# A graph attention layer with layer norm: the last group's epilogue in two halves, and its stores on three queues

### What does this kernel compute?

```python
Wh = x @ W
e = leaky_relu((Wh @ a[:128])[:, None] + (Wh @ a[128:])[None, :], 0.2)
mask = (adj > 0) | eye(N)
alpha = softmax(where(mask, e, -9e15), axis=1)
h = alpha @ Wh
y = x + h
out = (y - mean(y)) / sqrt(var(y) + 1e-5)      # per row
```

### Which lines change?

- The last five column tiles (`LAST = PR`) are worked in two passes: all five products of the first bank, then those of the second bank; the turning of the first bank's four tiles stands behind two products of the second pass.
- The epilogue of the last group has two parts, four of the eight output tiles each. Every step takes a part `p` and works on its tiles alone; the last part has the number `NG`.
- In the second part ScalarE scales two of the four tiles, VectorE the other two.
- The last group's stores are 64 KB each (a quadrant of one half): quadrants 0 and 1 on SyncE's queue, 2 on GpSimd's, 3 on ScalarE's.

The diff, without the branch for a wide range of scores, and without slices of the small tiles that follow the same pattern:

```diff
+    LAST = PR
+        PARTS = NG + 1
+        def tiles_of(p):
+            if p < NG - 1:
+                return range(G)
+            return range((p - NG + 1) * K, (p - NG + 2) * K)
+        def group_of(p):
+            return min(p, NG - 1)
...
 # SyncE
-            sp.wait_ge(o_out, 16 * Q * NG)
+            for h in range(H):
+                sp.wait_ge(o_ready, NG + 2 * h)
+                for b in range(2):
+                    sp.dma_start(out_rows[:, NG - 1, b, h, :],
+                                 o_sb[quadrant(b), h * K:(h + 1) * K, :].rearrange("p k d -> p (k d)")
+                                 ).then_inc(o_last, 16)
+            sp.wait_ge(o_out, O_ALL)
+            sp.wait_ge(o_last, O_LAST)
...
 # GpSimd
-                store(g)
+                if g < NG - 1:
+                    store(g)
+            for h in range(H):
+                pool.wait_ge(o_ready, NG + 2 * h)
+                pool.dma_start(out_rows[:, NG - 1, 2, h, :],
+                               o_sb[quadrant(2), h * K:(h + 1) * K, :].rearrange("p k d -> p (k d)")
+                               ).then_inc(o_out, 16)
...
 # ScalarE
             take_sums(NG - 1)
             std_of(NG - 1)
-            normalise(NG - 1)
+            normalise(NG - 1, tiles_of(NG - 1)).then_inc(o_ready, 1)
+            act.wait_ge(o_ready, NG)
+            act.dma_start(out_rows[:, NG - 1, 3, 0, :],
+                          o_sb[quadrant(3), 0:K, :].rearrange("p k d -> p (k d)")).then_inc(o_last, 16)
+            std_of(NG)
+            normalise(NG, tiles_of(NG)[:K // 2]).then_inc(o_ready, 1)
+            act.wait_ge(o_ready, NG + 2)
+            act.dma_start(out_rows[:, NG - 1, 3, 1, :],
+                          o_sb[quadrant(3), K:G, :].rearrange("p k d -> p (k d)")).then_inc(o_last, 16)
...
 # VectorE
-            clear_denominators(NG - 1)
...
-            shifts(NG - 1)
+            for p in range(NG - 1, PARTS):
+                clear_denominators(p)
+                invert_denominators(p)
+                add_residual(p)
+                row_stats(p)
+                row_variances(p)
+                invert_std(p)
+                shifts(p)
+            dve.wait_ge(rstd_ready, PARTS)
+            dve.wait_ge(o_out, (NG - 1) * (16 * Q))
+            for a in tiles_of(NG)[K // 2:]:
+                last = nc.vector.tensor_scalar(o_sb[:, a, :], y[:, a, :], rstd[:, a:a + 1], shift[:, a:a + 1],
+                                               ALU.mult, ALU.add)
+            last.then_inc(o_ready, 1)
...
 # TensorE
-            for n in range(NG * RT):
+            for n in range(NG * RT - LAST):
                 aggregate(n)
                 if n // RT > 0 and n % RT == 10:
                     turn_sums(n // RT - 1)
-            turn_sums(NG - 1)
+            for n in range(NG * RT - LAST, NG * RT):
+                pe.wait_ge(pt_ready, n + 1)
+                aggregate_first(n)
+            for n in range(NG * RT - LAST, NG * RT):
+                aggregate_second(n)
+                if n == NG * RT - LAST + 1:
+                    turn_sums(NG - 1)
+            turn_sums(NG)
```

More of the change, by code:

```diff
@@ L206, in gat_resnorm_kernel @@
         o_out = sem("o_out")
+        o_last = sem("o_last")
         diag_in = sem("diag_in")
@@ L231, in gat_resnorm_kernel @@
         SLOTS = NG * NC * H
+        O_ALL = 16 * (Q * (NG - 1) + H)
+        O_LAST = 16 * H * (Q - 1)
+        PARTS = NG + 1
[5 more added lines that the diff above has]
+            return min(p, NG - 1)
         def load_adj(queue, s, quadrants):
@@ L387, in take_sums, with std_of, normalise @@
                 nc.scalar.copy(ht[:, HF:GR], acc[g % 2][:, 1, :]).then_inc(ht_ready, 1)
[L389 to L397, removed]
+            def std_of(p):
+                tiles = slice(tiles_of(p)[0], tiles_of(p)[-1] + 1)
+                act.wait_ge(var_ready, p + 1)
+                nc.scalar.activation(std[:, tiles], mv[:, tiles, 1], ACT.Sqrt, bias=eps_sb[:, :]).then_inc(std_ready, 1)
+            def normalise(p, tiles):
+                act.wait_ge(rstd_ready, p + 1)
+                if p > 0:
+                    act.wait_ge(o_out, group_of(p) * (16 * Q))
+                for a in tiles:
                     last = nc.scalar.activation(o_sb[:, a, :], y[:, a, :], ACT.Identity, bias=shift[:, a:a + 1],
                                                 scale=rstd[:, a:a + 1])
-                last.then_inc(o_ready, 1)
+                return last
             for s in range(2, SLOTS):
@@ L409, in _ @@
                 elif g > 0 and at == 13:
-                    normalise(g - 1)
+                    normalise(g - 1, range(G)).then_inc(o_ready, 1)
             take_sums(NG - 1)
             std_of(NG - 1)
-            normalise(NG - 1)
+            normalise(NG - 1, tiles_of(NG - 1)).then_inc(o_ready, 1)
[7 more added lines that the diff above has]
+                          o_sb[quadrant(3), K:G, :].rearrange("p k d -> p (k d)")).then_inc(o_last, 16)
             act.wait_ge(wide_ready, 1)
@@ L514, in numerators, with clear_denominators, invert_denominators, add_residual @@
                                                ).then_inc(pt_ready, 1)
-            def clear_denominators(g):
-                dve.wait_ge(turned_ready, (g + 1) * (G // 2))
-                nc.vector.tensor_scalar(den.rearrange("p (b u) -> p b u", u=2), turned_tiles[:, :, :, D], TINY, None,
-                                        ALU.max).then_inc(den_ready, 1)
[L521 to L527, removed]
+            def clear_denominators(p):
+                tiles = tiles_of(p)
+                dve.wait_ge(turned_ready, group_of(p) * (G // 2) + (tiles[-1] + 1) // 2)
+                nc.vector.tensor_scalar(den[:, tiles[0]:tiles[-1] + 1].rearrange("p (b u) -> p b u", u=2),
+                                        turned_tiles[:, tiles[0] // 2:(tiles[-1] + 1) // 2, :, D], TINY, None,
+                                        ALU.max).then_inc(den_ready, 1)
+            def invert_denominators(p):
+                tiles = slice(tiles_of(p)[0], tiles_of(p)[-1] + 1)
+                dve.wait_ge(den_ready, p + 1)
+                nc.vector.reciprocal(rden[:, tiles], den[:, tiles]).then_inc(rden_ready, 1)
+            def add_residual(p):
+                g = group_of(p)
+                dve.wait_ge(rden_ready, p + 1)
+                if p > 0:
                     dve.wait_ge(o_ready, g)
-                for a in range(G):
+                for a in tiles_of(p):
                     last = nc.vector.scalar_tensor_tensor(out=y[:, a, :], in0=turned_tiles[:, a // 2, a % 2, 0:D],
@@ L533, in add_residual, with row_stats, row_variances, invert_std @@
                 last.then_inc(y_ready, 1)
-            def row_stats(g):
-                dve.wait_ge(y_ready, g + 1)
-                for a in range(G):
+            def row_stats(p):
+                dve.wait_ge(y_ready, p + 1)
+                for a in tiles_of(p):
                     last = nc.vector.bn_stats(stats[:, a, :], y[:, a, :])
                 last.then_inc(stats_ready, 1)
-            def row_variances(g):
-                dve.wait_ge(stats_ready, g + 1)
-                for a in range(G):
+            def row_variances(p):
+                dve.wait_ge(stats_ready, p + 1)
+                for a in tiles_of(p):
                     last = nc.vector.bn_aggr(mv[:, a, :], stats[:, a, :])
                 last.then_inc(var_ready, 1)
[L547 to L555, removed]
+            def invert_std(p):
+                tiles = slice(tiles_of(p)[0], tiles_of(p)[-1] + 1)
+                dve.wait_ge(std_ready, p + 1)
+                nc.vector.reciprocal(rstd[:, tiles], std[:, tiles]).then_inc(inv_ready, 1)
+            def shifts(p):
+                tiles = slice(tiles_of(p)[0], tiles_of(p)[-1] + 1)
+                dve.wait_ge(inv_ready, p + 1)
+                dve.wait_ge(var_ready, p + 1)
+                nc.vector.scalar_tensor_tensor(out=shift[:, tiles], in0=mv[:, tiles, 0], scalar=-1.0,
+                                               in1=rstd[:, tiles], op0=ALU.mult, op1=ALU.mult).then_inc(rstd_ready, 1)
             transpose_mask(0)
@@ L653, in _ @@
             with dve.If(is_wide > 0):
-                dve.wait_ge(o_out, 16 * Q * NG)
+                dve.wait_ge(o_out, O_ALL)
+                dve.wait_ge(o_last, O_LAST)
                 dve.wait_ge(diag_in, 16 * Q * G)
@@ L727, in aggregate, with aggregate_first @@
                 pe.wait_ge(pt_ready, n + 1)
+                aggregate_first(n)
+                aggregate_second(n)
+            def aggregate_first(n):
+                g, t = n // RT, n % RT
                 first = nc.tensor.matmul(acc[g % 2][:, 0, :], whv[:, t, 0:D], pt[:, n % PR, 0:HF],
@@ L731, in aggregate, with aggregate_second, turn_sums @@
                     first.then_inc(acc_ready, 1)
+            def aggregate_second(n):
+                g, t = n // RT, n % RT
                 nc.tensor.matmul(acc[g % 2][:, 1, :], whv[:, t, 0:D], pt[:, n % PR, HF:GR],
```

(3 more changed lines are left out.)

### What did one profiled run look like?

The page is one execution under the profiler, slowest core; times in us unless marked ns, Lnnn a source line. Parts: engine busy times, 40 slices in busy tenths (PEclk is TensorE's granted clock), DMA queues, the critical chain, the costliest instruction groups (busy, mean ns, idle before and its releaser), DMA issues.

```text
span 974.3 us, 7089 instructions
## 1 busy us (share of the span) xinstructions
PE 925.7 (95%) x2380; PEld 430.2 (44%) x2380; DVE 844.6 (87%) x936; ACT 506.9 (52%) x238; POOL 54.5 (6%) x73
## 2 busy tenths in 40 slices
PE   2859999999999999999999999999999999999992
PEld 2823444444444444444444444444444444444441
DVE  1589989999888998889988998889988999889982
ACT  1565554547455465627554575545645565554501
POOL 2082000000000000000000000000000000000000
PEclk9979999999999999999999999999999999999997
DMA  9999999999999999999999999999999999999300
GB/s 234 239 316 351 348 347 325 318 279 310 335 327 296 262 352 307 333 291 255 353 334 321 263 318 331 330 289 279 342 317 320 279 290 339 310 298 280 101 0 25
DMA packets 275690, 281.14 MB, mean 289 GB/s; under 512 B 9648, under 2 KB 271920, under 8 KB 275648
## 3 DMA queue, kind: packets, MB, share of 16 engines
q1 hardware_dynamic: 136448, 136.33, 50.1%
q10 hardware_dynamic: 136240, 135.35, 50.1%
q0 software_dynamic: 2960, 8.95, 2.7%
HBM read 276.37 MB, written 4.23 MB: 288 GB/s over the span
## 4 chain that ended last, share of the span: by engine, by line
PE 91%; DVE 3%; DMA 3%; issue 2%; ACT 1%; POOL 0%; POOLq 0%; ACTq 0%; DVEq 0%
PE acc L728 44%; PE acc L732 44%; DMA adj_sb<-in_adj_dram 2%; DVE pt L512 2%; PE turned L746 1%; DMA x_sb<-in_x_dram 1%; PE turned L684 0%; ACT mask_sb L357 0%; PE turned L694 0%; DVE mask_t L491 0%; DVE mask_t L484 0%; ACT o_sb L398 0%; DVE y L530 0%; PE acc L694 0%; DVE stats L538 0%
## 5 line engine op out<-in xcount | busy, mean ns | idle before, releaser
L512 DVE SCALAR_TENSOR_TENSOR pt<-rho,q,mask_t 128x1024 f32<-128x1024 f32 x512 | 641.9, 1284 | 72.9 <-PE acc L732 71.9
L357 ACT ACTIVATE mask_sb<-adj_sb 128x4096 uint8<-128x4096 int32 x128 | 458.8, 3612 | 367.2 <-DVE mask_t L484 332.4
L728 PE MATMUL acc<-pt,whv 128*128 128x512 f32 x1024 | 524.9, 594 | 11.5 <-DVE pt L512 11.3
L732 PE MATMUL acc<-pt,whv 128*128 128x512 f32 x1024 | 523.5, 593 | 0.0
L728 PEld LDWEIGHTS acc<-pt,whv 128*128 128x128 f32 x1024 | 193.3, 190 | 256.7 <-issue 240.8
L732 PEld LDWEIGHTS acc<-pt,whv 128*128 128x128 f32 x1024 | 194.9, 190 | 245.5 <-issue 245.5
L484 DVE STREAM_TRANSPOSE mask_t<-mask_sb 128x1024 uint32<-128x1024 uint32 x128 | 158.2, 1236 | 5.7 <-ACT mask_sb L357 5.7
L323 POOL DMA_DIRECT2D out_dram<-o_sb x32 | 17.1, 539 | 596.4 <-ACT o_sb L398 596.2
L398 ACT ACTIVATE o_sb<-y,shift,rstd 128x128 f32<-128x128 f32 x64 | 25.5, 479 | 7.0 <-issue 5.6
L385 ACT COPY ht<-acc 128x512 f32<-128x512 f32 x8 | 4.7, 583 | 46.9 <-PE acc L728 37.5
L303 POOL TENSOR_TENSOR whv<-whv,v 128x512 f32<-128x512 f32 x16 | 25.7, 1644 | 7.2 <-issue 7.2
(11 more groups left out here) (57 smaller groups left out, 85.0 us busy)
## 6 DMA issues: line engine op xcount, KB each, us to landing
adj_sb<-in_adj_dram SPq DMA_DIRECT2D x256, 512.0 KB, 13.2
adj_sb<-in_adj_dram ACTq DMA_DIRECT2D x256, 512.0 KB, 13.6
out_dram<-o_sb POOLq DMA_DIRECT2D x32, 128.0 KB, 5.6
rho<-rho_dram POOLq DMA_DIRECT2D x7, 512.0 KB, 7.4
x_sb<-in_x_dram SPq DMA_DIRECT2D x16, 128.0 KB, 6.2
x_sb<-in_x_dram POOLq DMA_DIRECT2D x8, 128.0 KB, 8.8
x_sb<-in_x_dram ACTq DMA_DIRECT2D x8, 128.0 KB, 6.5
w_sb<-in_L_gnn_W_dram ACTq DMA_DIRECT2D x1, 64.0 KB, 2.8
```

What stands on the lines that cost most here:

```text
L357: nc.scalar.activation(words, bits, ACT.Relu, scale=MASK_SCALE).then_inc(mask_ready, 1)
L512: nc.vector.scalar_tensor_tensor(out=pt[:, n % PR, :], in0=rho[:, g % 2, :], scalar=q[:, t:t + 1], in1=mask_bytes[w % MT][:, :, k], op0=AL ...
L728: first = nc.tensor.matmul(acc[g % 2][:, 0, :], whv[:, t, 0:D], pt[:, n % PR, 0:HF], start=t == 0, stop=t == RT - 1)
L732: nc.tensor.matmul(acc[g % 2][:, 1, :], whv[:, t, 0:D], pt[:, n % PR, HF:GR], start=t == 0, stop=t == RT - 1).then_inc(pt_used, 1)
```

### What were the times without the change?

| what | value |
|---|---|
| median of three runs | 974.71 us |
| the profiled execution's own time | 976.06 us |
| its span in the trace | 974.3 us |
| TensorE matmuls busy | 925.7 us, 95% of the span |
| VectorE busy | 844.6 us, 87% |
| ScalarE busy | 506.9 us, 52% |
| granted TensorE clock, mean | 0.986 of full speed |
| one copy of a bank to `ht` | 583 ns |
| one scaling of a 128 x 128 tile on ScalarE | 479 ns (mean of all 64) |
| one store of a group's quadrant | 128 KB |

### What was expected?

TensorE was taken to set the pace until the end, then one chain of turning, vector steps, scaling and stores. Scaling 4.0 us earlier plus 1.4 us from stores, 5.4 us less, gave 969.4 us, range 968.4 to 971.0.

### What happened to the run time?

Change in run time: -0.42%.

The changed kernel takes 971.25 us (median of six runs, 970.35 to 971.76), the kernel before 975.03 us in its six runs (974.47 to 976.74). The ratio of the executions' times is 0.9958, 95% interval 0.9946 to 0.9971: about 4.1 us less (2.8 to 5.3); the medians lie 3.78 us apart. The profiled execution took 971.76 us with a span of 970.0 us, against 976.06 and 974.3 us before.

What follows compares the result with a forecast made beforehand.

Steps and rivals of the forecast that it cites:

- 1.4 us for the stores: Kernel's end: with one or two stores per queue, the last starts 0.5 us after the scaling, not 1.9; 1.4 us less.
- The last five tiles bank by bank cost no wait: TensorE's last column tiles: their numerators are nearly all there when TensorE reaches them, so bank order should cost no wait.
- The scaling ends 4.0 us earlier: Last group's epilogue: the scaling ends at about 962.1 us instead of 966.1, 4.0 us less.
- copy and turns: After the second bank's last product: a copy of 0.6 us and four turns of 1.0 us, 1.6 us together.
- The steps from the denominators to the scaling's start: Second half's vector steps, denominators to shifts: about 3.5 us for four tiles, estimated from 5.8 us for eight.
- The scaling itself: Second half's scaling, two tiles on each of two engines: falls from 3.18 us to some 0.8 us.
- Landing stays near 2.5 us: Last stores, from issue to arrival: landing stays near 2.5 us after the change.
- The feared slow landing: Stores on the two load queues land 13 us after issue, giving about 979 us; chance of a slower kernel 0.02.

### Why was the prediction right, and where its sum was too large?

The main cause: the last half of the epilogue is shorter, and the first half runs while TensorE is still multiplying. VectorE's first step on the last group's sums moved from 10.72 to 7.10 us after the start of the fifth-last tile, and the scaling, which had ended 19.66 us after it, ends after 16.09 us. That is 3.57 us of the 4.60 us by which the stretch from that tile to the end became shorter; the stores give the other 1.03 us.

The prediction added 4.0 us for the earlier end of the scaling and 1.4 us for the stores, 5.4 us in all, and gave 969.4 us, at most 971.0 (974.71 less 5.4 is 969.3). The measured ratio makes 970.6 us of those 974.71, near the upper end of the range; the median of the changed kernel's six runs, 971.25 us, lies 0.25 us above it, beside 975.03 us for six runs of the kernel before. The mechanism was as forecast; the sum was too large, by 0.8 us against the tail and by 1.3 us against the ratio.

**The share of each part.** In steps from the kernel before: with only the stores spread over three queues the stretch is 27.09 us instead of 27.87 (0.78 less); halves and the scaling on two engines on top of that make it 25.00 (2.09 less, of which 0.26 lie behind the scaling, where the last stores now carry 64 KB each instead of 128); the bank order on top of both makes it 23.27 (1.73 less). The parts are not independent. The bank order alone, with the epilogue in one piece, costs 0.71 us, since the last turn ends later and all vector steps wait for it. Halves without the bank order bring the two halves behind one another on VectorE. Together they fill part of the 9.23 us in which VectorE had stood idle, waiting for the turned sums: 5.62 us of idle are left before its first step. Halves and divided scaling were not run apart. In the trace of the changed kernel four tiles on ScalarE took 1.65 us and two took 0.88, so an estimate for the dividing is 0.8 us of the 2.09.

These shares come from one profiled execution of each kernel. The scaling's end repeats to 0.01 us where the work ahead of it is the same (19.66 and 19.67 us; 16.09 and 16.09). From the scaling's end to the span's end, the same four stores in a row on GpSimd's queue took 8.06, 8.21 and 8.28 us in three executions, so the stores' terms are good to about 0.2 us.

**"The last five tiles bank by bank cost no wait": right.** The numerators were ahead of TensorE. Counted from the fifth-last tile's start, the first four turns ended at 7.06 us and the second bank's products at 9.66 us; the forecast had 7.07 and 9.67.

**"The scaling ends 4.0 us earlier": 3.57.** Three terms were short. From the second bank's last product to its last turn the forecast put 1.6 us (copy and turns); it took 1.88 (956.39 to 958.27), as the turns started 0.15 us after the copy's end and took 1.13 us instead of 1.0. The steps from the denominators to the scaling's start took 3.67 us for four tiles (958.27 to 961.94) where 3.5 had been estimated from 5.8 for eight; the short steps and the way over ScalarE for the root do not halve. The scaling itself took 0.88 us instead of 0.8. These make 0.53 us; the forecast's own rounding, from 962.0 up to 962.1, took back 0.1, which leaves about the 0.42 us by which the scaling ended later than forecast.

**"Landing stays near 2.5 us": too short for the last store.** The issue was sized rightly: the last store is issued 0.38 us after the scaling (963.20) instead of 1.88 (966.09 to 967.97), so 1.50 us less. But the four stores now travel at once, and the last to be issued landed after 2.9 us. The forecast of 1.4 us for the stores became 1.03. Putting all four back in a row on GpSimd's queue, with the rest of the change kept, made landing 2.2 to 2.6 us again; from scaling to the end it took 8.28 instead of 7.18 us, a loss of 1.10 us. That it is the company of the other stores that lengthens landing is supported by GpSimd's 128 KB store: in a row on its queue it landed in 2.4 to 2.6 us, beside three stores on other queues in 3.3. No run sent one store alone. The Trainium skill, "Trainium Kernel Development and Optimization", section "Key Constraints", says that transfers from these three queues share the same 16 DMA engines, and that issuing from several saves only the sequencer's issue time. The trace agrees: 1.50 us of issue are saved, and 0.4 us of them come back in the last store's landing.

**The feared slow landing did not come.** The prediction's way to a slower kernel was that stores on the two load queues land 13 us after issue, as loads did under traffic, for about 979 us (its own terms, 969.4 + 13 - 2.5, make 979.9). In the changed kernel the DMA engines were idle ahead of the first half's stores (busy share 0.00 from 940 to 955 us), and all eight stores landed in 1.7 to 2.9 us.

**From 4.6 us in the tail to about 4.1 us in the time.** The tail is the difference of two single executions, whose heads differ by 0.30 us; the measured 4.1 us has an interval of 2.8 to 5.3 that holds 4.6 and misses the forecast 5.4 by a little. Sum of the errors: 0.42 us in the epilogue and 0.37 in the stores, together the 0.8 us between 5.4 forecast and 4.60.

### What carries over to other kernels?

An epilogue behind the last tile is shortened by giving its first part to an engine that waits while the bound engine is still working. That needs both steps: the bound engine must finish one part of its sums early, and the epilogue must be cut so that this part can go on alone. Here the cut without the new order, with the scaling divided, gave part of the gain (2.09 us), and the new order of the products without the cut cost 0.71 us. For stores at the end, price the issue and the landing apart: here three queues side by side took 1.50 us of issue in a row away, and 0.4 us came back in the landing of the last store.

### What did the runs show of the hardware that was not expected?

Landing took longer with more under way at once. One queue's 128 KB stores, issued 0.53 us apart, landed in 2.2 to 2.6 us; four of 128 KB issued within 0.4 us landed in 2.3 to 3.4 us, GpSimd's among them in 3.3; four of 64 KB in 1.7 to 2.9 us, the first on SyncE's queue fastest and the second on that queue, issued last, slowest. How much of this is sharing between queues, and how much the order within one, was not parted. The Trainium skill, "DMA: Bandwidth & Descriptors", section "Anatomy of one DMA — SWDGE (gpsimd) path", fits a transfer on GpSimd's path by 2.0 us and its bytes at 436 GB/s; an estimate from that page is 2.3 us for one store of 128 KB, and 3.2 us if the 512 KB of four count together. GpSimd's measured 2.5 us in a row and 3.3 us beside three others lie a little above these. The fit is not for SyncE's queue, where the first 64 KB store landed in 1.7 us.

SyncE and ScalarE issued their stores 0.02 us after the scaling's end (962.82 to 962.84), GpSimd 0.28 us after it (963.10); one issue took SyncE 0.32 to 0.42 us in the second half, ScalarE 0.37 and GpSimd 0.51.

Single executions reach the end at scattered times, whatever the change: the fifth-last tile started at 944.01 to 946.73 us in six profiled executions, one of each kernel. Its distance from the end of the first mask on the chain of waits (at 49.46 to 51.97 us) is the same in all six to 0.3 us, 894.55 to 894.83 us. So the scatter arises in the first 52 us. In five of the six the chain waits for `adj` just before that mask; in the sixth, with the banks of a tile together, it comes over the steps on `x` and the scores, so that the loads are the cause is not shown for all. Counted from the tail's start, 0.8 us at the end of the kernel could be read from the trace though not from the time.
